# Down projection by seven products of blocks, with sums kept in SBUF and a residual added by the storing DMA

## The chip, the cores and the metric

One Trainium2 chip, all 8 cores, each running the same program on its own share of the tokens. The metric is the device time in microseconds of the slowest core. On a core, TensorE (PE), VectorE (DVE), ScalarE (ACT), GpSimd (POOL) and SyncE (SP, here a queue of DMAs) run their own instruction streams and meet at semaphores.

## What is computed

A transformer layer on x of shape (4, 2048, 2048): causal attention with 32 query heads and 8 key and value heads, then a feed-forward part whose weights are integers from 0 to 255 with a zero point of 128 and a scale per output row.

```python
x = x + _layernorm(attn(_layernorm(x), wq, wk, wv, wo))     # rope, causal softmax, @ wo
h = silu(ln @ Wg.T) * (ln @ Wu.T)                           # ln = _layernorm(x), inner size 8192
x = x + _layernorm(h @ Wd.T)                                # W = (wq - 128.0) * scale[:, None]
```

Two cores share a batch. Each computes keys and values for all 2048 tokens of it and everything else for 1024 of them.

## The kernel before

**Keys, values, queries.** The 2048 tokens go through in 16 tiles of 128 (`t`). SP loads a tile, VectorE and ScalarE normalize it, and it is transposed: by TensorE for the first five tiles, by a DMA transpose on the SP queue (`xt`, line 374) for the others. `k_mm(t)` (line 612) and `v_mm(t)` (line 625) are 16 matmuls each. GpSimd loads the key weight (`wk`), then the value weight (`wv`, line 474), then copies the core's own half of each transposed tile aside (`own(t)`, line 484). Between two of these copies, after t == 10, it issues the load of the first query weight (`wq_load(0)`, line 479), and `wq_load(1)` after the last.

**Attention and output projection** follow, and the sum of input and normalized attention (`x2`) is stored to a DRAM scratch, `x2scr`.

**Gate and up projection.** 62 groups of seven products (a scheme of Strassen's kind, `PRODUCTS`), 8 matmuls of 128x512 each (line 838), in order on TensorE. ScalarE takes the zero point off the weights (line 1043) and copies chains out of PSUM (line 1051), GpSimd and VectorE sum them (lines 554 to 560, 1364, 1366), VectorE also sums weight blocks (lines 1351 to 1356). The hidden values `h` are 64 blocks of 128 rows by 1024 tokens in bf16; there is room for `HS` = 40, and the first 24 (6 stores of 1 MB, `NSP`) go to a DRAM scratch `hscr`.

**Down projection.** Four quarters `hq` of 512 output columns. In each, eight banks of PSUM (one for each tile `tt` of 128 tokens) collect 64 matmuls: 16 weight loads `gi` of 128x2048 (`down_load`, line 563, 1 MB of integers in DRAM, cast to 0.5 MB of bf16 on the way), four matmuls deep each. That is 4 x 8 x 64 = 2048 matmuls (line 846). VectorE takes the zero point off every load (`wzd`, line 1300). At a quarter's end VectorE multiplies each bank by the output scale (`y_ev`, line 1434) and takes statistics (line 1438). The first quarter begins in banks that are free while the last sums of the group before are still read (lines 854 to 859), and SP brings the 24 stored blocks back. In the last quarter the tiles finish one after another. SP has loaded `x2` back from `x2scr` (line 450), ScalarE adds the mean's term (line 1104), VectorE adds the scaled `y` (`y_half`, line 1444) and SP stores halves of tiles of 512 KB (line 458).

## Time and profile before

| | |
|---|---|
| median of 3 runs | 1925.24 us (1920.1 to 1925.92) |
| span of the profiled execution, slowest core | 1922.4 us; its cores 1901.0 to 1922.4 |
| PE busy | 1829.8 us, 95% |
| DVE, ACT, POOL busy | 1016.2, 933.0, 515.0 us |
| gate and up products, line 838 | 749.9 us, 3472 matmuls |
| down projection, line 846 | 444.2 us, 2048 matmuls |

The profile is one execution on its slowest core, core 1. Busy times are summed over an engine's instructions; a busy TensorE need not be at full clock. The time of that execution outside the span isn't shown; the runs lie around the span within 4 us.

### The profile page before, as it was taken

What the parts mean: (1) busy time and instruction counts of PE and PEld (TensorE: products, weight loads), DVE (VectorE), ACT (ScalarE), POOL (GpSimd) and SP (SyncE); (2) the same over time, 40 slices, a digit from 0 to 9 for tenths busy, and PEclk for the clock granted to TensorE, in tenths of its full rate; (3) what the DMA queues carried; (4) which work ended last, traced back from release to release, by engine and by line L of the source; (5) the groups of instructions that cost most, each with busy time, mean ns of one, the idle gap of its engine ahead of it and who ended that gap; (6) DMA issues with size and microseconds to landing.
All of it is one profiled execution on the core that took longest, in us unless ns stands there. A gap on an engine that the chain in (4) does not pass through costs nothing.

```text
span 1922.4 us, 28521 instructions; the slowest of 8 cores (1901.0 to 1922.4 us)
## 1 busy us (share of the span) xinstructions
PE 1829.8 (95%) x9444; PEld 897.0 (47%) x9444; DVE 1016.2 (53%) x1726; ACT 933.0 (49%) x1165; POOL 515.0 (27%) x737
## 2 busy tenths in 40 slices
PE   4959899999989999999999999999999999999997
PEld 2425666666534444444444444444444444444443
DVE  5865778887746785555555555555553131031316
ACT  3533588888882236666666666666661000000004
POOL 0001233333340004444444444444442000000000
PEclk9989999999999999999999999999999999999999
DMA  9895323334176645555554444444448644444466
GB/s 203 201 141 77 56 45 67 67 71 73 24 160 186 182 110 102 110 108 109 109 109 87 87 87 87 87 88 88 88 87 193 149 76 77 77 76 77 77 145 259
DMA packets 114623, 206.75 MB, mean 108 GB/s; under 512 B 77585, under 2 KB 77969, under 8 KB 105905
## 3 DMA queue, kind: packets, MB, share of 16 engines
q0 software_dynamic: 30880, 121.71, 36.8%
q1 hardware_dynamic: 83602, 83.22, 16.3%
q8 instruction: 80, 1.31, 0.3%
q14 instruction: 61, 0.50, 0.1%
HBM read 285.13 MB, written 23.07 MB: 160 GB/s over the span
## 4 chain that ended last, share of the span: by engine, by line
PE 85%; DMA 6%; ACT 3%; DVE 3%; issue 2%; SPq 0%; POOL 0%; ACTq 0%; DVEq 0%; POOLq 0%
PE ps L838 39%; PE ps L846 20%; PE ps L756 6%; PE ps L716 6%; PE ps L736 5%; PE ps L673 4%; PE ps L625 2%; ACT slab L996 2%; DMA slab<-dsc 2%; DMA slab<-slab 2%; PE ps L612 2%; DMA slab<-wk_p 1%; DMA slab<-xb 1%; PE ps L783 0%; PE ps L791 0%
## 5 line engine op out<-in xcount | busy, mean ns | idle before, releaser
L838 PE MATMUL ps<-slab 128*128 128x512 bf16 x3472 | 749.9, 379 | 1.6 <-ACT slab L1051 1.6
L838 PEld LDWEIGHTS ps<-slab 128*128 128x128 bf16 x3472 | 339.5, 98 | 411.8 <-issue 2.6
L846 PE MATMUL ps<-slab 128*128 128x512 bf16 x2048 | 444.2, 380 | 3.8 <-DVE slab L1300 3.8
L846 PEld LDWEIGHTS ps<-slab 128*128 128x128 bf16 x2048 | 200.6, 98 | 247.2 <-issue 7.0
L1051 ACT COPY slab<-ps 128x512 f32<-128x512 f32 x310 | 181.3, 585 | 258.0 <-PE ps L838 257.1
L996 ACT ACTIVATE slab<-ps 128x1024 bf16<-128x1024 f32 (+1 forms) x288 | 274.5, 976 | 41.7 <-PE ps L716 37.9
L910 ACT ACTIVATE lnt<-mv,epsv 128x1 f32<-128x1 f32 x40 | 11.9, 298 | 506.4 <-DVE negm L1474 427.5
L1043 ACT ACTIVATE slab<-slab,qt 128x2048 bf16<-128x2048 bf16 x124 | 241.4, 1996 | 12.8 <-DMA slab<-wg_p 7.7
L513 POOL TENSOR_TENSOR slab<-slab,mask_s 128x128 bf16<-128x128 bf16 (+1 forms) x320 | 120.9, 388 | 266.7 <-ACT slab L996 265.3
L1300 DVE TENSOR_SCALAR slab<-slab 128x2048 bf16<-128x2048 bf16 x68 | 45.2, 690 | 272.2 <-DMA slab<-wd_p 235.3
L1364 DVE TENSOR_TENSOR slab<-ps,slab 128x512 f32<-128x512 f32 x62 | 42.9, 692 | 267.1 <-PE ps L838 257.7
L716 PE MATMUL ps<-slab 65*128 65x512 bf16 (+7 forms) x768 | 165.9, 317 | 17.3 <-ACT slab L996 16.8
L736 PE MATMUL ps<-slab 128*128 128x512 bf16 (+7 forms) x768 | 165.0, 316 | 1.4 <-POOL slab L513 1.2
L673 PE MATMUL ps<-slab 128*128 128x256 bf16 x1024 | 148.7, 274 | 4.6 <-DVE qt L1159 4.6
L554 POOL TENSOR_TENSOR slab<-slab 128x512 f32<-128x512 f32 x62 | 105.3, 1699 | 163.3 <-ACT slab L1051 163.2
L563 POOL DMA_DIRECT2D slab<-wd_p x64 | 36.1, 565 | 362.6 <-PE ps L846 357.0
L673 PEld LDWEIGHTS ps<-slab 128*128 128x128 bf16 x1024 | 94.2, 98 | 40.8 <-issue 5.8
L1267 DVE RECIPROCAL slab<-ps 64x512 f32<-64x512 f32 x32 | 107.4, 3355 | 8.2 <-PE ps L736 7.1
L756 PE MATMUL ps<-slab 128*128 128x512 bf16 x512 | 110.7, 379 | 0.0
L557 POOL TENSOR_TENSOR slab<-slab 128x512 f32<-128x512 f32 x62 | 78.3, 1263 | 113.1 <-ACT slab L1051 113.1
L716 PEld LDWEIGHTS ps<-slab 65*128 65x128 bf16 x768 | 69.0, 98 | 60.4 <-issue 36.9
L736 PEld LDWEIGHTS ps<-slab 128*128 128x128 bf16 x768 | 66.4, 97 | 53.8 <-issue 3.3
(113 smaller groups left out, 1593.7 us busy)
## 6 DMA issues: line engine op xcount, KB each, us to landing
slab<-wg_p POOLq DMA_DIRECT2D x64, 512.0 KB, 6.9
slab<-wu_p POOLq DMA_DIRECT2D x64, 512.0 KB, 7.0
slab<-wd_p POOLq DMA_DIRECT2D x64, 512.0 KB, 5.2
slab<-xb SPq DMA_DIRECT2D x16, 1024.0 KB, 7.1
slab<-wq_p POOLq DMA_DIRECT2D x8, 1024.0 KB, 8.1
slab<-xown SPq DMA_DIRECT2D x8, 1024.0 KB, 7.3
x2scr<-slab SPq DMA_DIRECT2D x8, 1024.0 KB, 4.8
slab<-x2scr SPq DMA_DIRECT2D x8, 1024.0 KB, 14.8
```

Of the source, the lines that this page charges most:

```text
L513: ins = e.tensor_tensor(out=view, in0=view, in1=c.mask_s[:, None, :].broadcast_to((128, n, 64)), op=OP.mult)
L554: own.inc(e.tensor_tensor(out=cp[3], in0=cp[3], in1=cp[4], op=OP.add))
L673: ins = e.matmul(bank(c, q_bank(g, p))[:, 0:256], c.xown_t[:, dm * 1024 + p * 128:dm * 1024 + (p + 1) * 128], c.wq[g % 2][:, dm * 256:(dm ...
L716: ins = e.matmul(bank(c, 2 * (i % 2) + b)[:, off:off + n], c.kT[:, g * 2048 + cc * 128:g * 2048 + (cc + 1) * 128], c.qT[g % 2][:, at:at + ...
L736: ins = e.matmul(bank(c, 4 + ch)[:, q0 - ch * 512:q0 - ch * 512 + n], c.v[:, vcol:vcol + 128], c.p[i % PS][:, b * 512 + off:b * 512 + off ...
L756: return e.matmul(bank(c, (p * 4 + j) % 6), c.attT[:, dm * 1024 + p * 128:dm * 1024 + (p + 1) * 128], c.wo[j][:, dm * 512:(dm + 1) * 512], ...
L838: ins = e.matmul(bank(c, chain_bank(n, name)), weight(n, wn)[:, k * 128:(k + 1) * 128], tokens(tn, k), start=(k == 0 and m not in AFTER), ...
L846: return e.matmul(bank(c, DBANK[tt]), hdown(c, ib)[:, tt * 128:(tt + 1) * 128], c.wd[(hq * 16 + i) % DS][:, ic * 512:(ic + 1) * 512], star ...
L996: e.activation(out=c.p[i % PS][:, c0:c1], in_=bank(c, 2 * (i % 2), 2)[:, c0:c1], func=ACT.Exp, bias=0.0, scale=1.0).then_inc(s.exp_done, 1)
L1043: e.activation(out=w, in_=w, func=ACT.Identity, bias=c.zpv, scale=1.0).then_inc(s.w_z, 1)
L1051: e.copy(out=c.cp[n % 2][m], in_=bank(c, chain_bank(n, PRODUCTS[m][0]))).then_inc(s.copied, 1)
L1267: own.inc(e.reciprocal(out=c.rden[nr:nr + 64, 0:512], in_=bank(c, 4)[dr:dr + 64, :]))
```

## The change

**The product.** `h` (1024 tokens by 8192) and the weight are split in 2 by 2 blocks, and the four block products become seven, in Winograd's form: `DOWN` names for each product its PSUM chain (X, Y or Z), the block of tokens (A11, A12, A22 or a sum S1 to S4) and the block of weights (B11, B21, B22 or a sum T1 to T4). The inner size goes in 8 chunks `u`, the outputs in 2 halves `j` of 1024 columns: 16 weight blocks, `WEIGHTS`. A pass `i` is one of them, the last pass two. A pass is two periods `g` (four in the last), 32 periods in all. A period has 7 products of 8 matmuls of 128x512.

**The sums.** No chain stays in PSUM over a pass: in each period VectorE reads four (`s1`, `s2`, `z2`, `y`) and adds them onto f32 sums in SBUF (`acc`), ScalarE copies three (`z1`, `s3`, `s4`) into two staging buffers and GpSimd adds those (`add`). ScalarE takes the zero point off the weights, and VectorE makes T1 to T4 once a pass and S1 to S4 once a chunk. In the last pass, scaling (GpSimd and VectorE), statistics, normalization and stores go in among the reads.

**The residual.** `x2` is stored to `out` itself, `x2scr` is gone, and GpSimd issues DMAs which add each normalized tile of 1 MB onto `out`.

**The rest.** 40 blocks of `h` are stored instead of 24 and come back chunk by chunk. `wq_load(0)` is issued ahead of the first `own`, right behind the value weight.

```diff
-NSP = (NIB - HS) // 4
+NSP = 10
@@ GpSimd, first stage
+    wq_load(0)
     for t in range(NK, NX):
         own(t)
-        if t == 10:
-            wq_load(0)
...
@@ the products
+DOWN = {1: ("X", "A11", "B11"), 2: ("Y", "A12", "B21"), 3: ("Z", "S4", "B22"), 4: ("X", "A22", "T4"),
+        5: ("Z", "S1", "T1"), 6: ("X", "S2", "T2"), 7: ("X", "S3", "T3")}
+CHUNK = [5, 6, 7, 0, 1, 2, 3, 4]
+PASSES = [(0, [0]), (1, [0]), (0, [1]), (1, [1]), (0, [2]), (1, [2]), (0, [3]), (1, [3]),
+          (0, [4]), (1, [4]), (0, [5]), (1, [5]), (0, [6]), (0, [7]), (1, [6, 7])]
...
@@ TensorE, each period
+    def p4(g):
+        e.wait_ge(s.rd_act, ACT_READ[(g, "s3")])
+        m = PERIODS[g][0] + len(PASSES[PERIODS[g][0]][1])
+        e.wait_ge(s.t_rdy, 4 * m)
+        product(g, 4).then_inc(s.dn4, 1)
...
+        if g == 0:
+            e.wait_ge(s.copied, 5 * NGRP)
+            e.wait_ge(s.c_dve, 2 * NGRP)
+            e.wait_ge(s.h_done, 2 * 48)
...
+        if g >= 2:
+            e.wait_ge(s.rd_act, ACT_READ[(g - 2, "s4")])
+        product(g, 1).then_inc(s.dn1, 1)
...
+        if g >= 1:
+            e.wait_ge(s.rd_z2, g)
+        product(g, 5).then_inc(s.dn5, 1)
+        if g >= 1:
+            p4(g - 1)
...
+        e.wait_ge(s.rd_s1, g + 1)
+        product(g, 6).then_inc(s.dn6, 1)
+        if g < NG2 - 1:
+            e.wait_ge(s.s_rdy, 4 * u + 4)
+            e.wait_ge(s.rd_act, ACT_READ[(g, "z1")])
+            product(g, 3).then_inc(s.dn3, 1)
+            if g >= 1:
+                e.wait_ge(s.rd_y, g)
+            product(g, 2).then_inc(s.dn2, 1)
+            e.wait_ge(s.t_rdy, 4 * m + 3)
+            e.wait_ge(s.s_rdy, 4 * u + 3)
+            e.wait_ge(s.rd_s2, g + 1)
+            product(g, 7).then_inc(s.dn7, 1)
...
@@ ScalarE, each period
+        read(g, "z1")
+        if g >= 1:
+            read(g - 1, "s4")
+        if m < NW - 1 and a == 0:
+            zero_d(m, "B11")
+            zero_d(m, "T3")
+        if m < NW - 1 and a == 1:
+            zero_d(m, "B21")
...
+        read(g, "s3")
+        if m < NW - 1 and a == 0:
+            zero_d(m, "B22")
@@ VectorE, each period
+        read(g, "s1")
+        if u:
+            for name in ("S1", "S2", "S3"):
+                s_sum(u, name)
...
+        if a == 1 and k < 0:
+            for name in ("T1", "T2", "T3"):
+                t_sum(i + 1, name)
...
+        read(g, "s2")
+        read(g, "z2")
...
+        read(g, "y")
+        if u:
+            s_sum(u, "S4")
+        if a == 1 and k < 0:
+            t_sum(i + 1, "T4")
@@ GpSimd, each period
+        if i >= 1 and a == 0 and i + 1 < NW - 1:
+            e.wait_ge(s.dn7, 2 * i)
+            for name in BLOCKS:
+                down_load(i + 1, name)
...
+        add(g, "z1")
...
+        if g >= 1:
+            add(g - 1, "s4")
...
+        if 0 <= k < 3:
+            scale(SCALED[2 * k])
+            if k == 2:
+                accumulate(0)
+            scale(SCALED[2 * k + 1])
+        if k == 3:
+            scale(SCALED[7])
+            accumulate(1)
+        add(g, "s3")
+    for n in range(2, NP):
+        accumulate(n)
...
+        e.dma_start(out=c.out[t * 128:(t + 1) * 128, 0:nq * 512].rearrange("p (q r) -> p q r", q=nq),
+                    in_=c.acc.rearrange("p (u r) -> p u r", r=512)[:, t:t + 8 * nq - 7:8],
+                    accum_op=OP.add).then_inc(s.out_st, 16)
@@ SP
+    for u in range(3, 8):
+        e.wait_ge(s.dn4, 4 * (u - 3) + 4)
+        for k in range(2):
+            e.wait_ge(s.hs_st[2 * CHUNK[u] + k], 16)
+            e.dma_start(out=c.raw[u % 3][:, k * 4096:(k + 1) * 4096],
+                        in_=c.hscr[2 * CHUNK[u] + k]).then_inc(s.h_in[u % 2], 16)
```

## Rows read from the trace of the kernel before

**Rows 1.** Cores: span and mean granted TensorE clock.

```profile
core 0: 1901.0 us, clock 0.993
...
core 1: 1922.4 us, clock 0.989
...
core 4: 1921.2 us, clock 0.988
```

**Rows 2.** Waits of TensorE, core 1: us in total, times, longest.

```profile
PE ps L612 <- DMA slab<-slab: 21.0, 1, 21.0
```

**Rows 3.** The same waits between 100 and 160 us, cores 0 and 4.

```profile
PE ps L612 <- DMA slab<-slab: 6.2, 1, 6.2
...
PE ps L612 <- DMA slab<-slab: 17.3, 1, 17.3
```

**Rows 4.** Timeline, 110 to 150 us: start, duration, engine, line.

```profile
116.32 0.53 POOL L479 DMA_DIRECT2D slab<-wq_p  x1
...
145.53 4.68 PE L612 MATMUL ps<-slab 128*128 128x512 bf16 x15 [21.00 <-DMA slab<-slab]
```

**Rows 5.** DMA transposes of line 374, from issue to landing.

```profile
DMA to landing us min/median/max: 4.3/8.1/31.4
```

**Rows 6.** Chain that ended last, down projection: start, us, what.

```profile
1507.36 345.51 PE ps L846 x1600
```

**Rows 7.** Timeline of TensorE, down projection; in brackets the idle time before.

```profile
1464.18 41.60 PE L846 MATMUL ps<-slab 128*128 128x512 bf16 x192
...
1507.36 351.54 PE L846 MATMUL ps<-slab 128*128 128x512 bf16 x1628 [1.58 <-DVE slab L1300]
...
1861.11 51.06 PE L846 MATMUL ps<-slab 128*128 128x512 bf16 x228 [2.22 <-DVE slab L1300]
```

**Rows 8.** Stretches: us, busy us of five engines, PEclk, DMA share, GB/s.

```profile
1860.00:1865.00 5.00, 3.89 (x11) 1.53 (x12) 2.50 (x5) 0.21 (x1) 0.00 (x0) 0.67 0.61 144
...
1865.00:1870.00 5.00, 5.00 (x25) 2.24 (x23) 0.00 (x0) 2.76 (x5) 0.00 (x0) 0.99 1.00 415
```

**Rows 9.** Groups by form: count | busy, mean ns | idle before.

```profile
L1043 ACT ACTIVATE slab<-slab,qt 128x2048 bf16<-128x2048 bf16 x124 | 241.4, 1996 | 12.8 <-DMA slab<-wg_p 7.7 <-DMA slab<-wu_p 5.1
...
L996 ACT ACTIVATE slab<-ps 128x1024 bf16<-128x1024 f32 x224 | 223.9, 1023 | 34.9 <-PE ps L716 33.6 <-PE ps L736 0.5
...
L557 POOL TENSOR_TENSOR slab<-slab 128x512 f32<-128x512 f32 x62 | 78.3, 1263 | 113.1 <-ACT slab L1051 113.1
...
L1364 DVE TENSOR_TENSOR slab<-ps,slab 128x512 f32<-128x512 f32 x62 | 42.9, 692 | 267.1 <-PE ps L838 257.7 <-POOL slab L557 6.1 <-POOL slab L560 3.3
...
L1156 DVE TENSOR_TENSOR slab<-ps,slab 128x256 f32<-128x256 f32 x16 | 6.8, 424 | 32.2 <-PE ps L612 31.3
...
L1342 DVE TENSOR_TENSOR slab<-slab 128x4096 bf16<-128x4096 bf16 x3 | 6.8, 2286 | 2.7 <-DMA slab<-slab 2.7
```

**Rows 10.** Timeline of GpSimd and VectorE, two pairs of sums.

```profile
900.55 1.59 POOL L554 TENSOR_TENSOR slab<-slab 128x512 f32<-128x512 f32 x1 [2.63 <-ACT slab L1051]
...
900.93 1.76 DVE L1356 TENSOR_TENSOR slab<-slab 128x1024 bf16<-128x1024 bf16 x1
...
1106.02 2.10 POOL L554 TENSOR_TENSOR slab<-slab 128x512 f32<-128x512 f32 x1 [2.63 <-ACT slab L1051]
...
1107.10 1.57 DVE L1355 TENSOR_TENSOR slab<-slab 128x1024 bf16<-128x1024 bf16 x1
```

**Rows 11.** Landing of weight loads (pairs); queues between 1475 and 1500 us.

```profile
DMA to landing us min/median/max: 5.0/6.9/28.6
...
q1 hardware_dynamic: 630, 4.52, 51.7%
...
q0 software_dynamic: 636, 2.28, 50.2%
```

**Rows 12.** The last VectorE pass; landing of the stores of out.

```profile
1916.82 1.28 DVE L1444 SCALAR_TENSOR_TENSOR slab<-slab,rstd 128x1024 f32<-128x1024 bf16 x1 [0.27 <-ACT slab L1104]
...
DMA to landing us min/median/max: 2.7/3.0/13.4
```

More of the change, by code:

```diff
@@ L36 @@
 BOUND = 8
-DS = 8
 NIB = 64
@@ new lines, in add, with scale @@
+    def add(g, name):
+        if not staged(g, name):
+            return
+        n = STAGE[(g, name)]
+        e.wait_ge(s.rd_act, ACT_READ[(g, name)])
+        if name == "s3" and not fresh(g):
+            e.wait_ge(s.pool_add, STAGE[(g, "z1")] + 1)
+        into = target(c, g, "C21" if name == "s4" else "C22")
+        e.tensor_tensor(out=into, in0=into, in1=c.stage[n % 2][:, 0:512 * width(g)], op=OP.add).then_inc(s.pool_add, 1)
+    def scale(t):
+        for q in range(2):
+            e.tensor_tensor(out=acc(c, q, t), in0=acc(c, q, t), in1=c.dsc_b[0][:, q * 512:(q + 1) * 512],
+                            op=OP.mult).then_inc(s.y_pool, 1)
@@ new lines, in product @@
+    def product(g, name):
+        i, a = PERIODS[g]
+        which, an, bn = DOWN[name]
+        us = PASSES[i][1]
+        dst = chain(c, g, which)
+        n = width(g)
+        for h in range(n):
+            for x, u in enumerate(us):
+                m = i + x
+                for k in range(4):
+                    t = a * n + h
+                    ins = e.matmul(dst[:, h * 512:(h + 1) * 512],
+                                   token_block(c, u, an)[:, k, t * 128:(t + 1) * 128],
+                                   weight_block(c, m, bn)[:, k * 512:(k + 1) * 512],
+                                   start=(x == 0 and k == 0 and name in (1, 2, 5)),
+                                   stop=(x == len(us) - 1 and k == 3), skip_group_check=True)
+        return ins
@@ new lines, in act_program @@
+    e.wait_ge(s.h_done, 2 * NIB)
+    e.wait_ge(s.prod, 7 * NGRP)
+    e.wait_ge(s.hs_st[9], 16)
+    for g in range(NG2):
+        i, a = PERIODS[g]
+        m = i + 1
+        k = g - FIRST_LAST
+        if k == 0:
+            _preload_set(c, e, [ACT.Exp, ACT.Ln])
+        read(g, "z1")
[6 more added lines that the diff above has]
+            zero_d(m, "B21")
+        if k == 1:
+            final(0)
+        if k == 2:
+            final(1)
+            final(2)
+        if k == 3:
+            final(3)
+        read(g, "s3")
+        if m < NW - 1 and a == 0:
+            zero_d(m, "B22")
@@ L1111, in dve_program @@
+    for n in range(4, NP):
+        final(n)
 def dve_program(c, e):
@@ L1441, in y_half @@
-    def y_half(tt, hf):
-        half = c.x2r[tt][:, hf * 1024:(hf + 1) * 1024]
-        return e.scalar_tensor_tensor(out=half, in0=c.y[tt][:, hf * 1024:(hf + 1) * 1024],
-                                      scalar=c.rstd[:, tt % 2:tt % 2 + 1], in1=half,
-                                      op0=OP.mult, op1=OP.add)
-    def y_out(tt):
-        for hf in range(2):
-            e.wait_ge(s.xr_done, 2 * tt + hf + 1)
-            y_half(tt, hf).then_inc(s.out_add, 1)
-    ahead = 6
-    e.wait_ge(s.dsc_in, 16)
@@ new lines, in dve_program, with read @@
+        if n == NGRP - 1:
+            for name in BLOCKS:
+                zero_d(0, name)
+            for name in ("T1", "T2", "T3", "T4"):
+                t_sum(0, name)
+    results(NGRP - 1)
+    def read(g, name):
+        x, done, block, sem = {"s1": ("X", s.dn1, "C11", s.rd_s1), "s2": ("X", s.dn6, "C12", s.rd_s2),
+                               "z2": ("Z", s.dn3, "C12", s.rd_z2), "y": ("Y", s.dn2, "C11", s.rd_y),
+                               "s4": ("X", s.dn4, "C21", s.c21_last)}[name]
+        e.wait_ge(done, g + 1)
+        if name == "z2":
+            e.wait_ge(s.rd_s2, g + 1)
+        if name == "y":
+            e.wait_ge(s.rd_s1, g + 1)
+        into = target(c, g, block)
+        if fresh(g) and name in ("s1", "s2"):
+            ins = e.tensor_copy(out=into, in_=chain(c, g, x))
+        else:
+            ins = e.tensor_tensor(out=into, in0=chain(c, g, x), in1=into, op=OP.add)
+        ins.then_inc(sem, 1)
@@ new lines, in stats, with early, late, finish @@
+    def stats(t, q):
+        own.inc(e.bn_stats(out=c.ystat[:, t * 24 + q * 6:t * 24 + q * 6 + 6], in_=acc(c, q, t)))
+    def early(t):
+        e.wait_ge(s.y_pool, 2 * SCALED.index(t) + 2)
+        for q in range(2):
+            stats(t, q)
+    def late(t, qs=(2, 3)):
+        for q in qs:
+            scaled(t, q)
+        for q in qs:
+            e.wait_ge(s.y_dve, c.n_dve)
+            stats(t, q)
+    def finish(t):
+        n = TILES.index(t)
+        k = n % 2
+        if n >= 2:
+            e.wait_ge(s.y_nmr, n - 1)
```

427 lines of the change are left out of this document (279 added, 148 removed).

## The prediction, made before the changed kernel was run

> **What bounds the kernel now.** I read the table of cores first. The slowest, core 1, spans 1922.4 us, core 0 only 1901.0 [rows 1]. The program is the same on all, so the next question is where core 1 loses 21 us. TensorE's waits answer it: one wait of 21.0 us, at the key product of line 612, for a DMA that writes the transposed tokens [rows 2]. Core 0 waits 6.2 us at the same place and core 4 17.3 [rows 3]. Without that wait the three stand at 1922.4 - 21.0 = 1901.4, 1894.8 and 1903.9: most of the spread between cores is this one stall. The timeline shows what lies beside it: GpSimd starts the first query weight at 116.32 us, TensorE comes back at 145.53 [rows 4], and the transposing DMAs, 8.1 us in the median, have one that took 31.4 [rows 5].
>
> The profile's first part has TensorE busy for 95% of the span, so the rest is to be looked for in the number of matmuls. In the down projection the chain of work that ended last has 1600 matmuls in 345.51 us, 0.216 us each [rows 6]. The stage runs from 1464.18 to 1861.11 + 51.06 = 1912.17, 448.0 us: 2048 x 0.216 = 442.3, two waits of 1.58 and 2.22 us [rows 7], and some slow matmuls after the second, where the granted clock of the stretch is 0.67, so part of it at the lower of the two levels (1.2 GHz); after the wait of 1.58 the matmuls ran on at full pace [rows 7, 8]. That slow piece cost 448.0 - 442.3 - 3.8 = 1.9 us. From 1912.17 to the end are 10.2 us.
>
> **First edit: the query weight.** It moves from behind the tenth own() to behind the value weight, so from 116 us to about 37 us. The transposes of line 374 then have only the loads of tokens beside them, as the median of 8.1 us has now. What is late next there: a tile's keys and values are 32 matmuls, 6.9 us at 0.216, and a transpose lands in 8.1 but is issued more than a tile ahead; the table of waits has this one wait for a transpose and no other, so TensorE stays the limit. The slowest core becomes core 4 without its stall: 1922.4 - 1903.9 = 18.5 us, and the restart is saved too (15 matmuls took 4.68 us [rows 4], 3.2 at full pace), say 1.3. The load's 1 MB (2 MB read) now falls into the stage where tokens 5 to 7 are loaded. At 415 GB/s read [rows 8] it takes 5 us of the engines; shared, tokens come up to 5 us later, of which VectorE, which has the ropes of the first tiles to do at that time, hides a part. Between 0 and 5 us lost, I take 2.5. Sum: -18.5 - 1.3 + 2.5 = **-17.3**; bounds -20 and 0 (the stall reappears elsewhere).
>
> **Second edit: 1792 matmuls for 2048.** Sixteen weight blocks x 7 products x 16 matmuls, in 32 periods of 56: 12.1 us a period, 387 us in all if nothing waits. That is 61.0 less than 448.0.
>
> **What the periods add.** All other numbers are for a normal period of two banks, in us from its start; products are 1.73 apart (P1, P5, P4 of the period before, P6, P3, P2, P7). I add 0.25 from a product's end to its reader and 0.1 back.
> - VectorE reads four chains: a 128x512 read of PSUM with an SBUF operand takes 0.69, a 128x256 0.424 [rows 9]; 256 columns more cost 0.268, so 1024 columns cost 0.692 + 2 x 0.268 = 1.23 and the fixed part is 0.16. The weight and token sums are 128x2048 bf16; 4096 columns take 2.29 [rows 9], so about 1.2. Per pass of two periods: 8 x 1.23 + 4 x 1.2 + on average 2 x 1.2 = 17.0 of 24.2.
> - ScalarE copies three chains, 1.02 each, and takes the zero point off four blocks at 2.0 [rows 9]: 14.1 of 24.2.
> - GpSimd adds three staged copies. 128x512 takes 1.26 [rows 9]; 1024 columns cost at most twice that, 2.5, and with VectorE's fixed part of 0.16 paid once 2.35, which I take: 14.1 of 24.2, and four DMA issues of 0.55.
> So TensorE remains the busiest. The local order decides. Two places are tight.
>
> *VectorE against GpSimd.* Where both work on SBUF they exclude each other: a GpSimd add of 1.26 took 2.10 and the VectorE sum beside it 1.57 instead of the 0.69 that 1024 columns cost by the row of 4096 ((2.29 - 0.16) / 4 + 0.16); another pair shows GpSimd getting in between two VectorE sums, the second of which took 1.76 [rows 10]. The reads of PSUM don't show this (mean 692). The Trainium skill, "SBUF — State Buffer", section "SBUF: two separate sides", says that whoever starts first holds the shared port pair for the whole instruction; the trace agrees (2.10 = 1.26 + the rest of VectorE's sums).
> In an odd period: read s1 2.0-3.2; T1 asks at 3.2, but GpSimd's s3 add began at 3.1 (s3 was copied late, see below) and holds on to 5.5, so T1 to 6.7; then GpSimd's z1 add until 9.0; T2 and T3 until 11.4; read s2 until 12.6. P7 wants to start at 10.4. The stall is 2.3 by this order, 4.6 if GpSimd's s4 add gets in before T3, 0 if T2 and T3 go ahead of the z1 add. I take 1.5, between the first and the last, in each of the nine passes without a load of tokens: 13.5.
>
> *The weight blocks.* GpSimd issues the next four only when the s3 add is through, at 3.7. A load of a pair lands in 5.0 to 6.9 us from its issue [rows 11]; I take 6.1 for the first, each further one about 2.5 later (1 MB at 415 GB/s [rows 8]): B11 at 9.8, T3 at 12.2. ScalarE zeroes both before it copies s3, so s3 is copied at 15.2; P4 wants it at 15.5. It just fits. In five passes (periods 4, 8, ... 20) 2 MB of tokens come back from DRAM at the same moment. Where they did so before, the two queues shared: 4.52 MB of tokens beside 2.28 MB of weights in 25 us [rows 11], 91 GB/s for the weights. Then T3 lands at 16, s3 is copied at 19, P4 is 3.5 late. That delays the odd period's products and gives its sums the room they lacked, so 3.5 stands for the pass: 17.5.
> Last pass: statistics, scaling and normalization come among the reads, up to 11.8 us of VectorE in a period: 4. Stalls together **35**, bounds 4 and 100.
>
> **The start.** Before, line 846 began in banks that were free. Now P1 waits for the last sums out of PSUM: 0.25 + 0.69 and a signal: **+1.0**. The four more stores of tokens lie under the gate and up products, as the six do now.
>
> **The end.** Before 10.2. After the last matmul VectorE has one read, three scalings and stats in turn (about 7), ScalarE's two small steps, a 128x2048 normalization: the last accumulating DMA is issued at about 11. GpSimd can issue accumulations 2 to 7 only after its last s3 add, 1.3 before TensorE's end: 6 MB are still to go. No accumulating DMA is in the trace. Bounds: at the full 415 GB/s [rows 8] 2.5 us per MB, 15 in all, hidden but for the last: end at 11 + 4 = 15. If each byte is read twice, 5 (I use 4.8): 6 x 4.8 - 1.3 + 1.0 = 28.5. If it goes at half of that again, 57. I take 28.5, **+18.3**. The residual's load (x2scr, 8 MB) and its last two 1.28 us passes [rows 12] go away, but lie inside the 10.2.
> The Trainium skill, "Collectives: The Full Stack", section "The bandwidth ceiling: the fold count and why AG ≠ RS ≠ AR", puts an adding DMA at half of a copying one because it has two reads; no run shows it here yet. By it the end would be this 28.5, by the plain store's 3.0 for 512 KB [rows 12] about 16.
>
> **Sum.** 1922.4 - 17.3 + 1.0 - 61.0 + 35 + 18.3 = 1898.4. The three runs lie at 1920.1 to 1925.9 with a median 2.8 above this span: **1901**.
>
> **Rivals.**
> - A, forecast: 1901, own range 1882 to 1918. Chance 0.44.
> - B, the periods flow: T2 goes ahead of the z1 add and the loads land in time; stalls 5 instead of 35: 1871. For it: no engine is over 71% of a pass. 0.22.
> - C, other side: GpSimd takes the port before T3 in every odd period. 4.6, and behind it the slow piece seen after the wait of 2.22 us (1.9): 6.5 x 14 passes + 4 = 95 instead of 35: 1961. It decides from 35 + 24 = 59 us of stalls on, 3.9 a pass. For it: one of the two pairs of rows 10 shows this order. Against: the other doesn't. 0.16.
> - D, the accumulating DMAs need 10 us per MB: end 60, +31: 1932. 0.08.
> - E, the stall of line 612 stays or moves to 40-70 us: 17 less gain: 1918. 0.10.
>
> A change is told from none at about 0.3%, 6 us. Faster: A 0.43, B 0.22, E 0.05 = 0.70. Same: 0.01 + 0.05 + 0.02 of D = 0.08. Slower: 0.22. Range: from 1862 (B with a cheap end) to 1940 (D, and C where it is mild); C beyond and the lowest ends are left out.
>
> **What would show it.** The cores' spans within 8 us of each other and no wait over 5 at line 612; 1792 matmuls 0.216 apart; odd periods with TensorE waiting for VectorE's s2 read at P7, passes with token loads waiting for ScalarE's s3 copy at P4; GpSimd adds of 2.3 stretched beyond 3; six accumulations landing one behind the other for 25 to 30 us after the last matmul. Wrong if the waits in the periods sum to under 10 or over 60, if an accumulation takes under 3 or over 8 us, or if the query weight's load delays tokens 5 to 7 by more than 5.

## The result and the profile after

The changed kernel takes **1976.22 us** (median of 4 runs, the lowest 1972.52) against 1925.58 for the kernel before on the same chip: **ratio 1.026, 95% interval 1.0238 to 1.0282**, 2.6% slower. Some executions of any kernel here are slow, at a lower clock on one die or both, and such runs (2061.16 is one) are left out of every ratio and gain given below. The forecast was 1901, its range ended at 1940, and the time lies beyond rival C's 1961.

The table of cores of the changed kernel (span, mean granted TensorE clock), as [rows 1]:

```profile
core 0: 1971.0 us, clock 0.972
core 1: 1952.3 us, clock 0.974
...
core 6: 1947.3 us, clock 0.976
```

The clock is the first difference: .971 to .976 on all eight cores against .988 to .993. The spans are the second: four cores stand at 1966.2 to 1971.0, four at 1947.3 to 1956.6, where spans within 8 us of each other had been forecast. TensorE's waits of core 0 as in [rows 2] (us in total, times, longest):

```profile
PE ps L1008 <- DVE slab L1735: 40.6, 16, 4.6
...
PE ps L1008 <- ACT slab L1293: 18.8, 10, 4.4
...
PE ps L777 <- DVE slab L1398: 7.0, 1, 7.0
...
PE ps L1008 <- DVE slab L1672: 3.5, 1, 3.5
```

Line 1008 is the matmul of the down projection, 1735 VectorE's read of a finished chain, 1293 ScalarE's copy of one, 1672 the weight sum T1, 777 the value product. The long wait for a transpose [rows 2] is gone. The wait at the value product has grown from 2.9 to 7.0. The groups, as [rows 9] (count | busy, mean ns | idle before):

```profile
L1008 PE MATMUL ps<-slab 128*128 128x512 bf16 x1792 | 414.5, 394 | 66.2 <-DVE slab L1735 40.6 <-ACT slab L1293 18.8 <-DVE slab L1672 3.5
...
L684 POOL TENSOR_TENSOR slab<-slab 128x1024 f32<-128x1024 f32 x76 | 197.2, 2612 | 197.8 <-ACT slab L1293 197.8
...
L1735 DVE TENSOR_TENSOR slab<-ps,slab 128x1024 f32<-128x1024 f32 x104 | 125.2, 1220 | 62.9 <-PE ps L1008 60.5 <-DVE slab L1735 0.5
...
L1280 ACT ACTIVATE slab<-slab,qt 128x2048 bf16<-128x2048 bf16 x56 | 112.1, 2003 | 71.2 <-DMA slab<-wd_p 71.1
...
L1293 ACT COPY slab<-ps 128x1024 f32<-128x1024 f32 x84 | 84.1, 1009 | 160.9 <-PE ps L1008 160.2 <-POOL slab L684 0.8
...
L1677 DVE TENSOR_TENSOR slab<-slab 128x2048 bf16<-128x2048 bf16 x16 | 49.9, 3121 | 0.0
...
L1696 DVE TENSOR_TENSOR slab<-slab 128x2048 bf16<-128x2048 bf16 x8 | 38.0, 4755 | 0.8
```

There are 1792 matmuls, as the change says, and single instructions cost what was estimated: reads 1.22 us (1.23), copies 1.01 (1.02), zero points 2.00 (2.0). Line 1677 is the weight sum T3, line 1696 the token sum S2. A sum of this size took 1.22 alone (estimate 1.2), but T3 took 3.12 on average and S2 4.76.

Where the time went, in us, slowest core against slowest core:

| stretch | before, core 1 | after, core 0 | difference | predicted |
|---|---|---|---|---|
| up to the last gate and up product | 1464.2 | 1450.0 | -14.2 | -17.3 |
| start of the down projection | 0 | 3.0 | +3.0 | +1.0 |
| down products, first to last | 448.0 | 477.7 | +29.7 | -26.0 |
| after the last matmul | 10.2 | 40.3 | +30.1 | +18.3 |
| span | 1922.4 | 1971.0 | +48.6 | -24.0 |

The 477.7 us run from 1452.98 to 1923.67 + 7.03. Pure matmul work is 1792 x 0.216 = 387.0. TensorE waits 66.2 - 3.0 (the start) = 63.2 in it. What is left, 477.7 - 387.0 - 63.2 = **27.5**, is matmuls that ran slower; two of three stretches of the stage (columns as in [rows 8]) show the clock beside them:

```profile
1500.00:1600.00 100.00, 84.38 (x364) 36.17 (x362) 67.40 (x45) 42.50 (x32) 53.00 (x31) 0.95 0.45 106
1600.00:1700.00 100.00, 87.41 (x381) 37.93 (x380) 73.50 (x47) 45.16 (x33) 60.14 (x36) 0.95 0.47 106
```

In these two TensorE is busy for 84 to 87 of 100 us and no other engine for more than 74: nothing is full, each waits for another in turn. One pass on TensorE, as [rows 7]; two waits for ScalarE's copy, two for VectorE's read:

```profile
1642.70 3.61 PE L1008 MATMUL ps<-slab 128*128 128x512 bf16 x16 [1.20 <-ACT slab L1293]
1648.89 3.61 PE L1008 MATMUL ps<-slab 128*128 128x512 bf16 x16 [2.58 <-ACT slab L1293]
1653.89 12.25 PE L1008 MATMUL ps<-slab 128*128 128x512 bf16 x56 [1.38 <-DVE slab L1735]
1669.84 22.36 PE L1008 MATMUL ps<-slab 128*128 128x512 bf16 x90 [3.71 <-DVE slab L1735]
```

GpSimd at that time, which answers to [rows 10]:

```profile
1648.89 5.93 POOL L684 TENSOR_TENSOR slab<-slab 128x1024 f32<-128x1024 f32 x2 [3.74 <-ACT slab L1293]
1657.14 2.41 POOL L684 TENSOR_TENSOR slab<-slab 128x1024 f32<-128x1024 f32 x1 [2.32 <-ACT slab L1293]
1659.49 2.16 POOL L651 DMA_DIRECT2D slab<-wd_p  x4
1661.64 4.69 POOL L684 TENSOR_TENSOR slab<-slab 128x1024 f32<-128x1024 f32 x2
```

VectorE in the same time (1675 is T2; 1693, 1696 and 1698 are the token sums S1, S2 and S3):

```profile
1648.08 1.22 DVE L1675 TENSOR_TENSOR slab<-slab 128x2048 bf16<-128x2048 bf16 x1 [5.14 <-ACT slab L1280]
1649.23 3.38 DVE L1677 TENSOR_TENSOR slab<-slab 128x2048 bf16<-128x2048 bf16 x1
...
1658.75 1.88 DVE L1693 TENSOR_TENSOR slab<-slab 128x2048 bf16<-128x2048 bf16 x1
1660.73 6.69 DVE L1696 TENSOR_TENSOR slab<-slab 128x2048 bf16<-128x2048 bf16 x1
1667.35 1.21 DVE L1698 TENSOR_TENSOR slab<-slab 128x2048 bf16<-128x2048 bf16 x1
1668.48 3.67 DVE L1735 TENSOR_TENSOR slab<-ps,slab 128x1024 f32<-128x1024 f32 x3
```

Two things are to be seen. GpSimd's add at 1648.89 gets in between T2 and T3, so T3 (1649.23) takes 3.38: rival C's order. And S2, recorded from 1660.73, runs beside the end of the four DMA issues (to 1661.65) and two adds in a row (to 1666.33), and ends at 1667.42, 1.1 behind them: it was let in only when GpSimd paused. S1 before it took 1.88, across the end of the add and the first of these issues, so the issues by themselves don't keep a sum out; why S2 didn't get in between them and the adds isn't shown. The three reads queued behind S2 and S3 start at 1668.48, and TensorE, which needs the first of them, comes back at 1669.84 after 3.71. The four loads of line 651 come late too, behind the s3 add of 1657.14; over the stage such loads landed as this answer says (pairs in [rows 11]: 5.0/6.9/28.6):

```profile
DMA to landing us min/median/max: 5.0/9.1/19.1
```

ScalarE stands 71 us in all for these landings (line 1280), and as its zero points are ahead of the s3 copy in its queue, TensorE waits 18.8 us for that copy.

The end on GpSimd, where line 698 issues an accumulation:

```profile
1908.24 1.21 POOL L698 DMA_DIRECT2D out<-slab  x1
...
1923.16 1.24 POOL L698 DMA_DIRECT2D out<-slab  x1
...
1928.46 1.29 POOL L698 DMA_DIRECT2D out<-slab  x1
...
1942.49 1.19 POOL L698 DMA_DIRECT2D out<-slab  x1 [0.49 <-issue]
```

Stretches of the end (last two columns: busy share of the DMA engines, GB/s):

```profile
1935.00:1940.00 5.00, 0.00 (x0) 0.00 (x0) 4.32 (x10) 3.33 (x6) 2.12 (x3) 0.50 1.09 162
...
1950.00:1955.00 5.00, 0.00 (x0) 0.00 (x0) 0.00 (x0) 0.00 (x0) 0.00 (x0) 0.50 1.13 207
...
1965.00:1971.00 6.00, 0.00 (x0) 0.00 (x0) 0.00 (x0) 0.00 (x0) 0.00 (x0) 0.50 0.11 19
```

The last issue is 11.8 behind TensorE's end (1930.70), as expected (11). But seven accumulations, 7 MB, are issued from 1923.16 on, and they keep the DMA engines full until about 1966: 43 / 7 = **6.1 us per MB**. In [rows 12] a store of 512 KB landed in 3.0.

### The profile page after: what moved, and what is told of

Read it like the earlier page. It is cut to its first block, busy times and chain, and to the rows that moved or that the text cites. A ratio compares the mean times of both kernels' runs of the same rounds, so it can differ in the third digit from the quotient of the medians.

```text
span 1971.0 us, 29481 instructions; the slowest of 8 cores (1947.3 to 1971.0 us)
## 1 busy us (share of the span) xinstructions
PE 1802.1 (91%) x9188; PEld 875.8 (44%) x9188; DVE 1295.6 (66%) x1864; ACT 1128.7 (57%) x1310; POOL 761.6 (39%) x852
## 4 chain that ended last, share of the span: by engine, by line
PE 76%; DMA 7%; issue 5%; DVE 4%; ACT 4%; POOL 1%; DVEq 0%; ACTq 0%; POOLq 0%; SPq 0%
PE ps L990 38%; PE ps L1008 13%; PE ps L908 5%; PE ps L868 5%; PE ps L888 5%; PE ps L825 4%; DMA slab<-wd_p 4%; PE ps L777 3%; ACT slab L1182 2%; PE ps L764 2%; DMA slab<-xb 1%; DVE slab L1735 1%; DMA slab<-wk_p 1%; DMA slab<-wv_p 1%; POOL slab L684 1%
## 5 line engine op out<-in xcount | busy, mean ns | idle before, releaser
L990 PE MATMUL ps<-slab 128*128 128x512 bf16 x3472 | 751.7, 380 | 4.2 <-ACT slab L1237 4.2
L990 PEld LDWEIGHTS ps<-slab 128*128 128x128 bf16 x3472 | 339.9, 98 | 415.9 <-issue 7.8
L1008 PE MATMUL ps<-slab 128*128 128x512 bf16 x1792 | 414.5, 394 | 66.2 <-DVE slab L1735 40.6
L1008 PEld LDWEIGHTS ps<-slab 128*128 128x128 bf16 x1792 | 178.8, 101 | 301.9 <-issue 111.6
L684 POOL TENSOR_TENSOR slab<-slab 128x1024 f32<-128x1024 f32 (+1 forms) x87 | 212.8, 2461 | 211.9 <-ACT slab L1293 211.9
L1229 ACT ACTIVATE slab<-slab,qt 128x2048 bf16<-128x2048 bf16 x124 | 241.4, 1996 | 16.5 <-DMA slab<-wg_p 15.9
L1293 ACT COPY slab<-ps 128x1024 f32<-128x1024 f32 (+1 forms) x95 | 90.5, 960 | 193.8 <-PE ps L1008 193.1
L1735 DVE TENSOR_TENSOR slab<-ps,slab 128x1024 f32<-128x1024 f32 (+1 forms) x121 | 136.8, 1145 | 71.2 <-PE ps L1008 68.6
L868 PE MATMUL ps<-slab 65*128 65x512 bf16 (+7 forms) x768 | 165.7, 317 | 17.3 <-ACT slab L1182 16.7
L1280 ACT ACTIVATE slab<-slab,qt 128x2048 bf16<-128x2048 bf16 x56 | 112.1, 2003 | 71.2 <-DMA slab<-wd_p 71.1
L825 PEld LDWEIGHTS ps<-slab 128*128 128x128 bf16 x1024 | 94.3, 98 | 40.9 <-issue 5.7
L908 PE MATMUL ps<-slab 128*128 128x512 bf16 x512 | 110.7, 379 | 0.0
L619 POOL DMA_DIRECT2D slab<-wu_p x62 | 34.0, 552 | 164.9 <-PE ps L908 109.2
```

What stands on the lines that cost most here:

```text
L684: e.tensor_tensor(out=into, in0=into, in1=c.stage[n % 2][:, 0:512 * width(g)], op=OP.add).then_inc(s.pool_add, 1)
L825: ins = e.matmul(bank(c, q_bank(g, p))[:, 0:256], c.xown_t[:, dm * 1024 + p * 128:dm * 1024 + (p + 1) * 128], c.wq[g % 2][:, dm * 256:(dm ...
L868: ins = e.matmul(bank(c, 2 * (i % 2) + b)[:, off:off + n], c.kT[:, g * 2048 + cc * 128:g * 2048 + (cc + 1) * 128], c.qT[g % 2][:, at:at + ...
L908: return e.matmul(bank(c, (p * 4 + j) % 6), c.attT[:, dm * 1024 + p * 128:dm * 1024 + (p + 1) * 128], c.wo[j][:, dm * 512:(dm + 1) * 512], ...
L990: ins = e.matmul(bank(c, chain_bank(n, name)), weight(n, wn)[:, k * 128:(k + 1) * 128], tokens(tn, k), start=(k == 0 and m not in AFTER), ...
L1008: ins = e.matmul(dst[:, h * 512:(h + 1) * 512], token_block(c, u, an)[:, k, t * 128:(t + 1) * 128], weight_block(c, m, bn)[:, k * 512:(k + ...
```

## Experiments

The theory after the result: (1) the 90.7 us beside pure matmul work have two separate causes, the SBUF port that VectorE and GpSimd share and the weight blocks that come too late, and the slow matmuls follow from the waits; (2) the end is the slower rate of the accumulating DMAs. Rivals: one cause only (the port, or the loads); the lower clock is no consequence of waits; the end is set by VectorE's last passes or by the order of issue. Each ratio is to the kernel before, on the same chip, with its 95% interval; 0.1% is 1.9 us. The changed kernel itself didn't run again: a gain over it is its ratio of 1.026 less the ratio of the run, and is uncertain by the intervals of both, some 6 to 8 us. The first four experiments share one chip. Both edits, plain stores, earlier accumulations and all three share a second; thin adds with both edits and the last three experiments a third.

The first chip has a property that matters for the reading of profiles: with every kernel, the one before too, its cores 4 to 7 have a lower granted clock (0.985 in the mean against 0.990 on cores 0 to 3 with the kernel before), and the profiles of the slowest core come from there. Where the clock matters, cores 0 to 3 are read instead.

### The query weight alone

The kernel before, with only the load moved:

```
+    wq_load(0)
     for t in range(NK, NX):
         own(t)
-        if t == 10:
-            wq_load(0)
```

> The kernel before with one edit alone: the first query weight is loaded right behind the value weight. If the first edit gives back the stall at the key product, this kernel is 12 to 17 us faster than the one before (the changed kernel ended its gate and up stage 14.2 us earlier than the kernel before, and paid about 4 us more at the value product for tokens that came later). If the stall depends on something else than this load, it is within 5 us of before.

Measured: 0.9942 [0.9922, 0.9963], 11 us faster, 7 to 15 by the interval (12 to 17 expected). The long wait for a transpose is gone; the value product (here line 624) waits once:

```profile
PE ps L624 <- DVE slab L1158: 6.0, 1, 6.0
```

So the sign of the first edit was right. Its price is seen in the changed kernel too. VectorE waits for a tile of tokens (xb), and TensorE then for VectorE:

```profile
60.85 2.47 DVE L1366 BATCH_NORM_STATS2 stat<-slab 128x6 f32<-128x512 f32 x4 [4.16 <-DMA slab<-xb]
```

```profile
65.60 6.37 PE L777 MATMUL ps<-slab 128*128 128x512 bf16 x16 [6.96 <-DVE slab L1398]
```

The sixteen matmuls behind the wait took 6.37 us, 3.5 at full pace; in the kernel before they took 5.30 behind a wait of 2.92.

### GpSimd's adds made thin

The changed kernel with adds of 64 columns instead of 1024 or 512; most of their sums are left out, all waits and signals stay:

```
-        e.tensor_tensor(out=into, in0=into, in1=c.stage[n % 2][:, 0:512 * width(g)], op=OP.add).then_inc(s.pool_add, 1)
+        e.tensor_tensor(out=into[:, 0:64], in0=into[:, 0:64], in1=c.stage[n % 2][:, 0:64], op=OP.add).then_inc(s.pool_add, 1)
```

> The changed kernel, but each of GpSimd's adds of a staged copy works on 64 columns instead of 512 or 1024 (most of the sums z1, s3, s4 are left out; every wait stays). Theory 1, GpSimd and VectorE shut each other out: the weight and token sums of 2048 columns all take 1.2 us, TensorE's waits for VectorE in the down projection fall from 47 us to under 15, and the kernel gets 40 us or more faster. It also starts the weight loads about 2.3 us earlier in a pass, so ScalarE's waits for them fall a little. Theory 2, late weight loads rule: waits for VectorE's reads stay over 25 us, since T2 waits for ScalarE's zero point in any case.

Measured: 1916.14 in the faster of two runs against 1935.2, the median of the kernel before: 0.990, with too few runs for an interval. That is about 69 us under the changed kernel; 40 or more were expected if the two engines shut each other out. Groups of matmuls and of T3:

```profile
L1008 PE MATMUL ps<-slab 128*128 128x512 bf16 x1756 | 398.1, 387 | 14.9 <-ACT slab L1293 7.7 <-DVE slab L1601 2.3 <-DVE slab L1735 2.3
...
L1677 DVE TENSOR_TENSOR slab<-slab 128x2048 bf16<-128x2048 bf16 x16 | 22.0, 1378 | 0.0
```

T3 falls from 3.12 to 1.38 us and the waits for VectorE's reads from 40.6 to 2.3. All 96 weight and token sums together hold VectorE for 123.3 us instead of 192.5: it is GpSimd's adds that stretch them. Waits for ScalarE fall from 18.8 to 7.7, over all cores from between 11.5 and 19.3 to between 0.4 and 7.7, though the loads land no sooner after their issue (9.4 us in the median). They are issued sooner: in the pass at 1640 us 0.7 us behind the s3 copy, in the pass shown above 2.6, with the full add between. So this run doesn't part the port from the time that GpSimd's adds take in its own queue, and the late loads are in part a consequence of the adds. (36 matmul records are missing here; the products are the same 1792.)

The same experiment bears on the slow matmuls. The longest stretches without a wait, of core 3 and of core 7:

```profile
1580.43 204.62 PE L1008 MATMUL ps<-slab 128*128 128x512 bf16 x944 [0.31 <-ACT slab L1293]
```

```profile
1452.52 217.78 PE L1008 MATMUL ps<-slab 128*128 128x512 bf16 x976 [2.08 <-DVE slab L1601]
```

On core 3 the matmuls are 0.217 apart. Over the whole stage it has 2.9 us of slow matmuls beside the 387.0 of pure work, and 22.0 to 28.8 is what the changed kernel has on its cores: when the waits go, they go. On core 7, of the four with the lower clock, 976 matmuls take 217.78 us for 210.8, without a wait among them. That loss belongs to those cores of that chip and not to the kernel.

### The sums spread between the reads

The changed kernel; S2, S3, T2 and T3 move from behind the read of s1 to behind those of s2 and z2, so that a read is never more than a sum or two away:

```
         read(g, "s1")
         if u:
-            for name in ("S1", "S2", "S3"):
-                s_sum(u, name)
+            s_sum(u, "S1")
...
         if a == 1 and k < 0:
-            for name in ("T1", "T2", "T3"):
-                t_sum(i + 1, name)
+            t_sum(i + 1, "T1")
...
         read(g, "s2")
+        if u:
+            s_sum(u, "S2")
+        if a == 1 and k < 0:
+            t_sum(i + 1, "T2")
         read(g, "z2")
+        if u:
+            s_sum(u, "S3")
+        if a == 1 and k < 0:
+            t_sum(i + 1, "T3")
```

> The changed kernel with the sums of weights and tokens spread over VectorE's reads: T1 and S1 behind s1, T2 and S2 behind s2, T3 and S3 behind z2, T4 and S4 behind y, instead of three in a row ahead of s2. If it is the row of three in front of s2 that holds P7, TensorE's waits for VectorE fall from 47 us to about 15 and the kernel gets 30 to 50 us faster than the changed one (1976), that is 1925 to 1946. If the late zero point (T2 cannot start before it) is the cause, s2 is freed just the same, and what is left shows as waits for ScalarE's s3 copy, 19 us as now. If the port rules whatever the order, the gain is under 15 us.

Measured: 1.0135 [1.0097, 1.0173]. Against the 1.026 of the change that is 24 us back, between the 15 and the 30 that were to part the two theories: neither came. Waits:

```profile
PE ps L1008 <- DVE slab L1735: 29.5, 26, 3.5
...
PE ps L1008 <- ACT slab L1293: 12.0, 7, 3.4
```

More waits, but shorter ones. The sums together still hold VectorE for 201.6 us (192.5 before the edit): the two engines meet as much as before, but less stands behind each meeting.

### Each weight block loaded when its slot is free

The changed kernel; instead of four issues in one row at the head of a pass, B11 is issued behind P1 of the odd period, then B22, B21 and T3 behind P3, P2 and P7:

```
-        if i >= 1 and a == 0 and i + 1 < NW - 1:
-            e.wait_ge(s.dn7, 2 * i)
-            for name in BLOCKS:
-                down_load(i + 1, name)
...
         add(g, "z1")
+        ahead = a == 1 and i + 2 < NW - 1
+        if ahead:
+            e.wait_ge(s.dn1, g + 1)
+            down_load(i + 2, "B11")
...
             add(g - 1, "s4")
+        if ahead:
+            for name, done in (("B22", s.dn3), ("B21", s.dn2), ("T3", s.dn7)):
+                e.wait_ge(done, g + 1)
+                down_load(i + 2, name)
```

> The changed kernel with each block of weights loaded as soon as the product that reads its slot is through (B11 behind P1, B22 behind P3, B21 behind P2, T3 behind P7 of the pass's last period), so up to 12 us earlier, instead of four together after the s3 add. If late loads are behind the waits for ScalarE's s3 copy (18.8 us) and behind T2, both go: the kernel gets 25 to 50 us faster than 1976. If VectorE's order alone is the cause, only the 19 us and their slow matmuls go: 20 to 30 us faster.

Measured: 1.0119 [1.0091, 1.0146], 27 us back. Waits:

```profile
PE ps L1011 <- DVE slab L1738: 21.6, 12, 3.6
...
PE ps L1011 <- ACT slab L1296: 4.9, 1, 4.9
```

The waits for ScalarE's copy fall from ten to one on this core and to none on cores 0 to 3, against 11.5 to 18.8 us on those cores of the changed kernel. So the late loads cost their share, and issuing them early takes it away with the adds left as they are. The waits for VectorE hardly fall by it. The 21.6 above are of core 6, one of the four with the lower clock; cores 0 to 3 wait 40.6 to 45.2 us for VectorE in the stage, where the changed kernel has 44.1 to 47.1.

### Both

The two edits together.

> Both the spread sums and the early loads in the changed kernel. Alone they gave about 24 and 27 us (ratios to before of 1.0135 and 1.0119 against 1.026). If the two causes are separate, both gains add: ratio 0.997 to 1.002, and nearly all of the 63 us of waits in the periods are gone. If they are one chain (late loads make T2 late, the row of three holds s2), the sum is 30 to 35 us: ratio 1.007 to 1.010.

Measured: 1.0014 [1.0, 1.0028]: as fast as the kernel before. 24 + 27 = 51 was the sum of the two, 47 came, and 30 to 35 if they had been one chain: the two edits take away separate losses. The losses share a root all the same, as thin adds by themselves bring 69. The down products take 425.4 us instead of 477.7, 52 less; 7.7 are given back at the end, which is 48.0 now, since the accumulations can't keep up with products that end earlier. Of the slow matmuls, 22.0 to 28.8 us by core in the changed kernel, 7 to 13 are left (on the six cores whose records are whole; here 36 are missing):

```profile
L1011 PE MATMUL ps<-slab 128*128 128x512 bf16 x1756 | 393.6, 382 | 34.8 <-DVE slab L1738 23.5 <-DVE slab L1675 4.6 <-DVE slab L1604 3.0
```

The waits that are left fall into a rhythm, one in one or two periods:

```profile
1541.20 12.25 PE L1011 MATMUL ps<-slab 128*128 128x512 bf16 x55 [0.90 <-DVE slab L1738]
1554.35 24.33 PE L1011 MATMUL ps<-slab 128*128 128x512 bf16 x110 [0.90 <-DVE slab L1738]
```

Does the clock follow the waits? Here is the same stretch, first of this kernel:

```profile
1500.00:1620.00 120.00, 114.03 (x517) 51.06 (x527) 95.44 (x63) 66.75 (x49) 76.33 (x45) 1.00 0.59 131
```

and then of the one with the loads alone, on core 1, with one of the stretches between two waits in it:

```profile
1500.00:1620.00 120.00, 110.03 (x478) 47.94 (x477) 91.54 (x58) 57.93 (x44) 72.51 (x42) 0.94 0.53 112
```

```profile
1539.77 40.79 PE L1011 MATMUL ps<-slab 128*128 128x512 bf16 x168 [2.42 <-DVE slab L1738]
```

With waits of 0.90 the clock is 1.00, on all eight cores. With waits of 2.40 to 2.74 it is 0.93 to 0.97 on cores 0 to 3, and behind the wait of 2.42 the 168 matmuls take 40.79 us, 4.5 more than at full pace; behind another of 2.40 the 56 of the next stretch lose nothing to speak of (12.25 us). So the longer waits go with the lower clock, though not each of them. TensorE also stands longer in all there, and the two kernels ran on different chips. What sets the clock isn't settled by these runs.

### Both, and thin adds

The same kernel with adds of 64 columns, sums left out as above.

> Spread sums and early loads with GpSimd's adds of 64 columns (most of the staged sums left out). What is left of the waits in the periods with both repairs (about 24 us for VectorE's reads) is the lock between GpSimd and VectorE if it now falls under 5, and the kernel is 15 to 25 us faster than with the full adds (ratio 0.978 to 0.988). If VectorE's own load is too high for the order, 15 us of waits remain.

Measured: 0.988 [0.9852, 0.9909], 26 us under the kernel with both edits (15 to 25 expected), by ratios from two chips.

```profile
L1011 PE MATMUL ps<-slab 128*128 128x512 bf16 x1792 | 390.8, 381 | 11.7 <-ACT slab L1296 4.8 <-DVE slab L1604 3.0 <-DVE slab L1738 2.3
```

The rhythm of 0.90 is gone, and the products take 399.5, 12.5 over pure work. The loads are early in both kernels, so what both edits leave are GpSimd's 87 adds: about 26 us. The waits they caused were for VectorE's reads (23.5 us, now 2.3), and VectorE's sums are back at 1.21 to 1.35 us, so it is by the port that they did it.

### Plain stores at the end

The changed kernel with accum_op=OP.add dropped from both DMAs of accumulate(); the residual isn't added.

> The changed kernel with the residual left out: GpSimd's stores at the end write over the output instead of adding to it; queue, sizes and order stay. If an accumulating DMA costs its second read, the 40.3 us behind the last matmul fall to about 20 (7 MB at up to 400 GB/s, the last issued 12 us behind the last matmul), so 20 us faster than the changed kernel. If it is GpSimd's late issue or its queue that fills the end, it gains less than 8.

Measured: 1.0158 [1.0123, 1.0193], 20 us under the changed kernel. The last matmul ends at 1934.9, the kernel at 1955.9: 21.0 behind it instead of 40.3. Stretches:

```profile
1935.00:1940.00 5.00, 0.00 (x0) 0.00 (x0) 4.52 (x9) 3.06 (x6) 2.63 (x4) 0.91 1.01 360
...
1945.00:1950.00 5.00, 0.00 (x0) 0.00 (x0) 1.08 (x1) 0.00 (x0) 0.71 (x1) 0.50 0.94 351
```

The same bytes go at 351 to 372 GB/s, where the accumulating ones went at 153 to 207. That each byte is read a second time would account for a half; the read itself isn't in any row. Of the 30.1 us more at the end 19.3 are the adding itself. The other 10.8 would be there with plain stores: the last one is issued 11.8 behind the last matmul, at 1946.7, behind the statistics and scalings of the last tiles, and the DMA engines are full until 1950.

### Accumulations issued earlier

The changed kernel; accumulate(0) and (1) go ahead of the z1 adds of the last two periods, (2) and (3) ahead of the last s3 add.

> The changed kernel with the accumulating DMAs issued as soon as their tile is ready: tile 0 before the third period of the last pass, 1 before the fourth, 2 and 3 inside it, instead of two in the pass and six behind it. The end is a row of DMAs of about 6 us per MB; in the changed kernel it starts for good at 1923 and holds 7 MB. If that row sets the end, three of the tiles move ahead of it: 10 to 15 us faster than the changed kernel. If the last tile's own chain sets it (issued 12 us behind the last matmul), under 3.

Measured: 1.0228 [1.0206, 1.0251], 6 us back where 10 to 15 were expected, and the two intervals overlap. The end shrinks from 40.3 to 38.8 only. The last matmul ends 4.0 us earlier, but the gate and up products had already ended 5.2 earlier, in a part that the edit doesn't touch; there is as much waiting as before (38.3 for VectorE, 22.0 for ScalarE). A miss: the accumulations did start earlier, but were not a matter of GpSimd's queue alone. What holds them up besides was not looked into; each needs a tile that VectorE and ScalarE have finished, and the last is issued 15.6 behind the last matmul, where it was 11.8.

### All three, and where the query load goes

The two edits and the earlier accumulations together:

> Spread sums, early loads and early accumulating DMAs together. If the changed kernel loses on these three alone, it comes out faster than the kernel before: 0.985 to 0.995 (of the 48.6 us lost, about 45 from the periods and 12 from the end come back). If the lock between GpSimd and VectorE keeps the periods from flowing whatever the order, 1.00 to 1.01.

Measured: 0.9955 [0.9938, 0.9971], 9 us faster than the kernel before (0.985 to 0.995 expected); products 423.3, end 41.3 instead of 48.0. With the products flowing, the earlier issue is worth 9 us by the medians and 11 by the ratios (0.0059), on one chip; that it is worth more than by itself (6) isn't told by these intervals.

The kernel before, the load of the query weight behind the landing of token tile 7 (a wait ahead of wq_load(0), which is placed as in the first experiment):

> The kernel before with the first query weight loaded as soon as token tile 7 has landed (about 61 us): behind the crowded loads of tokens, just ahead of the first DMA transpose at about 65 us. With the load behind the value weight the kernel was 0.58% faster (ratio 0.9942), and TensorE's wait at the value product had grown from 2.9 to about 6 us. If the cost there is the sharing of the DMA engines, that wait falls back to 3 and the kernel gains some 4 us more: ratio 0.990 to 0.993. If a query load slows whatever transposes run beside it, the first ones (65 to 75 us) take 30 us instead of 8 and TensorE waits at the key product near 80: ratio 0.995 to 1.0.

Measured: **0.9931 [0.9908, 0.9955]**, 1909.96 us against 1924.52, the lowest ratio of the kernels that leave nothing out, though its interval covers the 0.9942 of the first experiment and the 0.994 of the next: the three placements can't be ranked, and the further 4 us that were expected aren't shown. The load is issued at 63.55 us, the value product waits 2.7 instead of 6.0, and TensorE waits 0.9 for a transpose.

The kernel before with the same load at t == 5 instead of t == 10, among the transposes:

> The kernel before with the first query weight loaded behind the first copied tile instead of the sixth, so at about 75 us, with tokens and transposes in flight as at 116. If the stall comes from a query load among transposes, it only moves: a transpose of about 30 us near 80, a wait of 6 to 21 us at the key product, and the time is that of before. If it needs the state of things at 116 us, the wait is gone and the time is 15 us less.

Measured: 0.994 [0.9918, 0.9963]. Issued at 72.94 us, and TensorE waits 1.5 us for a transpose; they land in 4.3/7.6/10.4. Of the two outcomes set down ahead, the stall that moves along didn't come. So a query load beside transposes isn't enough to hold one up for 31.4 us [rows 5] (16.0 to 31.4 over the eight cores); it takes something of the state at 116 us that these runs don't name.

All three edits and the load behind tile 7:

> All three repairs of the changed kernel (spread sums, early loads, early accumulating DMAs; ratio 0.9955 together) with the query weight loaded behind token tile 7. If that placement saves the wait at the value product, another 3 to 5 us: 0.992 to 0.994. If it brings the stall of the transposes back, 1.000 or more.

Measured: 0.9949 [0.9929, 0.9969]. The wait of 6.7 at the value product is 2.9 now, but 3 to 5 us of time were expected from it, and against the kernel without this edit the gain is 0.0006, not to be told from none: the intervals of the two lie on each other, and they ran on different chips.

## Why the prediction was wrong

The mechanism was seen in nearly all its parts, and rival C named the order that came. Four terms of the sum came out dearer than forecast, two of them by much.

**Stalls in the periods (35, bounds 4 and 100; measured 90.7: 63.2 of waits, 27.5 of slow matmuls).** This is the step that failed; it is 56 of the 73 us between the forecast span and the measured one. Three things in it:

- *VectorE against GpSimd, 1.5 a pass.* I took a value between 0 (T2 and T3 ahead of the z1 add) and 2.3 (behind it), and left 4.6, GpSimd's s4 add ahead of T3 as well, to rival C. The trace has this last as a rule: T3 takes 3.12 in the mean over all 16 passes. The Trainium skill, "SBUF — State Buffer", section "SBUF: two separate sides", on which the prediction leaned, has whoever starts first hold the shared port for the whole instruction. The trace goes further: S2 stood through the end of a row of DMA issues and two adds, 6.69 us for 1.22, and took 4.76 in the mean of eight. I had costed one add per collision and none of the four issues, and no collision of the token sums. With the adds thin, the waits for these reads are 2.3, with early loads as with late ones; with the sums spread, 24 us come back. That part is shown.
- *The weight blocks, "it just fits".* A margin of 0.3 us was taken for no stall at all in passes without token loads. The loads were issued late, landed in 9.1 in the median (6.1 was taken for the first and 8.5 for the second, up to 19.1 came), and blocked ScalarE's queue. Ten waits, 18.8 us. Loading each block once its slot is free took nine of them away and 27 us. That is shown, and the gain adds to that of the spread sums. That the loads were late lay in part with the add ahead of them in GpSimd's queue: with thin adds ScalarE cost TensorE 0.4 to 7.7 us.
- *Slow matmuls, none in the forecast.* The row for it stood there: 1.9 us lost behind one wait of 2.22 [rows 7, 8]. I charged it only in rival C. Some 30 waits went with 27.5 us of it, about 1 us each; a forecast with waits of over 2 us in every pass must carry it. With waits of 0.90 the clock stayed at 1.00. Thin adds took the waits and the slow matmuls away together.

**The end (28.5, +18.3; measured 40.3, +30.1).** The last issue came where it was put (11.8 against 11). The rate was 6.1 us per MB instead of 4.8, and seven accumulations were to go instead of six: 7 x 6.1 = 43 from 1923.16, against 6 x 4.8. That the adding makes the DMA go at half its rate is borne out by the plain store: 351 to 372 GB/s against 153 to 207, a little worse than half. The Trainium skill, "Collectives: The Full Stack", section "The bandwidth ceiling: the fold count and why AG ≠ RS ≠ AR", puts the adding step of a ring of cores at half of the copying one, for its two source reads, and the trace agrees in the ratio. Rival D's 10 us per MB was not reached.

**The start (+1.0; measured +3.0).** The wait is for the last sums of line 1601 out of PSUM, as said, but the last of the weight sums stood ahead of them in VectorE's queue: it ended at 1451.43, and the gate and up products had ended at 1450.01.

**The query weight (-17.3; measured -14.2 in the whole change, 11 us alone).** The long wait is gone. The value product waits 7.0 instead of 2.9 and runs slowly behind it, where 2.5 were taken in all. Alone the edit gives 11 us in the medians and not 14 to 17: the stall of 21.0 was the longest of eight cores in one execution (5.6 to 21.0 over the cores), and I priced every run by it.

**What held.** 1792 matmuls and 387.0 us of pure work; every duration of an instruction that nothing disturbed; no effect of the four more stores; which engine waits for which, at which products. Of the signs, "wrong if the waits in the periods sum to over 60" came true with 63.2; the cores' spans within 8 us did not come, they are 23.7 apart, and the four longer ones are those that wait longer for ScalarE (16.9 to 19.3 us against 11.5 to 14.6).

**Of the rivals:** B, that the periods flow, comes about only with thin adds. C was 95 us by 6.5 a pass; 90.7 came, and it should have had a good part of A's chance: one of the two pairs of [rows 10] showed its order, and nothing in the queues spoke for the other at T3.

## What to carry over

A wait that "just fits" or takes "something between the two orders" is the cost to size first: write both engines' queues down with the second order, and add what stands behind the waiting instruction in its queue. When an engine is relieved of an eighth of its work through sums on two others, those others must not share a port at the moment TensorE needs them; spread the sums between the reads, and issue each load when its own slot is free rather than four in a row (together 47 us here). Read a profile for its clock only from cores whose clock is not lower with every kernel: the waits for VectorE seemed halved by the early loads on such a core and were not on the others. Move the residual into an adding DMA only where the stores leave early: at the end of this kernel it cost 19.3 us for 7 MB.

## What was not expected of the hardware

- GpSimd kept VectorE's sums off SBUF over instructions that follow each other without a gap: a sum of 1.22 us took 6.69 beside the end of four DMA issues and two adds of 4.69 in all, and the same sum 4.76 in the mean of eight.
- An accumulating f32 DMA took 6.1 us per MB, at 153 to 207 GB/s with the DMA engines full, where the same store without the add went at 351 to 372; its issue takes GpSimd 1.2 to 1.3 us instead of 0.75.
- The kernel with waits of 0.90 kept the clock at 1.00 over 120 us on all eight cores, the one with waits of 2.40 to 2.74 had 0.93 to 0.97 on the four cores that can be compared.
- On one chip cores 4 to 7 had a lower granted clock than cores 0 to 3 with every kernel, also without a wait: 976 matmuls in a row took 217.78 us for 210.8.
- The same load of 1 MB (2 MB read) held a transpose up for 31.4 us when issued at 116 us, and none for more than 15.1 when issued at 36, 63 or 73 us. Why is open.
